# Filling TensorE's waits with unread products at the end of an adaptive-LayerNorm block

## The chip, the cores and the metric

The kernel runs on one core of one Trainium2 chip. The metric is the device time of one execution in microseconds (us), the median of several runs. The engines are TensorE (PE in the profile; its weight loads stand apart as PEld), VectorE (DVE), ScalarE (ACT), GpSimd (POOL) and SyncE (SP), which starts most transfers.

## The reference

One block works on x of 8 x 1024 tokens x 256 features: a modulated LayerNorm, linear attention with a residual and a second LayerNorm, then a modulated LayerNorm, a product with weights and activations quantised in blocks of 32, and a gated residual.

```python
h = _layernorm(x, axis=-1) * (1 + ca) + sa
x = x + ga * _L0_attn_ref(h, Wq, bq, Wk, bk, Wv, bv, Wo, bo, gamma, beta)
h = _layernorm(x, axis=-1) * (1 + cb) + sb
x = x + gb * _L0_ffn_ref(h, weight, bias)

def _L0_attn_ref(x, ...):
    q = jax.nn.elu(q) + 1.0
    k = jax.nn.elu(k) + 1.0
    k = k / jnp.sqrt(jnp.sum(k * k, axis=-1, keepdims=True) + EPS)
    scores = jnp.einsum('bhqd,bhkd->bhqk', q, k)
    attn = jnp.einsum('bhqk,bhkd->bhqd', scores, v)
    ...
def _L0_ffn_ref(x, weight, bias):
    xq, xs = _mx_quantize(x2)
    wq, ws = _mx_quantize(w2)
    out = xd @ wd.T + bias
```

## The kernel before, in words

The tokens are taken in 32 pairs of two 128-token tiles, four pairs to a batch. For each pair the kernel normalises x, transposes it (transpose_x), projects k and q (project_k, project_q) and gathers a 256 x 256 product over the batch in one of two PSUM banks, b_g0 and b_g1 (accumulate_g). Once per batch that sum becomes one matrix (kv_product, m_product, copied out of the bank by ScalarE, which raises m_ready). project_y multiplies q by it. Then the second half of the block follows: DVE and ScalarE normalise, GpSimd scales and shifts (L408, L401), DVE takes the maximum of each block of 32 (L1284) and its inverse, GpSimd quantises (L416) and scales back (L426). TensorE transposes the result into b_tr (transpose_xd, L944), ScalarE copies it out (xd_high, L645), DVE forms its low part (xd_low, L1307), ScalarE puts the bias into b_f (seed_f, L636), TensorE projects it (project_f, recorded at the helper's line L836), and DVE adds the residual (make_res, L1316), after which SyncE stores the pair.

project_f splits its operands into a high and a low part and makes twelve products of 256 columns for the pairs up to 27. For the last four pairs (28 to 31) it makes four products of whole float32 operands, which the trace shows as eight instructions, and needs no low part.

b_f and b_tr are each one bank. So seed_f of a pair waits for make_res of the pair before, and transpose_xd waits until ScalarE or DVE has read the pair before out of b_tr. The quantised pair xd is one buffer too: L426 of a pair waits for transpose_xd of the pair before.

The order of the work on each engine is written out by hand as a list of calls. The drain is the end of these lists: after project_q(31) no work of the first half is left, and TensorE has project_y of 28 to 31 and transpose_xd and project_f of 25 to 31. project_y(31) writes b_g0; b_g1 is last read when ScalarE copies the matrix of batch 7, which raises m_ready to 8. open_bank, run once near the start for b_f, multiplies a 128 x 128 identity (ident_r) by 512 columns of the weights (w_hi[:, 0]) into a bank.

Of the kernel before, what the change touches and what calls it, by code (L numbers as in the profile page):

```python
# [34 lines left out]
def adaln_block(nc, x, wq, bq, wk, bk, wv, bv, wo, bo, gamma, beta, w_ffn, b_ffn, c, wmod, out):  # L35
# [12 lines left out]
    BATCH, SEQ, D = x.shape  # L48
# [20 lines left out]
    with ExitStack() as ctx:  # L69
        def sb(name, shape, dt=F32):  # L70
            return ctx.enter_context(nc.sbuf_tensor(name, shape, dt))

        def sem(name):
            return ctx.enter_context(nc.semaphore(name))
# [73 lines left out]
        ident_r = sb("ident_r", [P, P], F32R)  # L148
# [3 lines left out]
        w_hi = sb("w_hi", [P, DC, 2 * D], F32R)  # L152
# [20 lines left out]
        def bank(name):  # L173
            return ctx.enter_context(nc.psum_tensor(name, [P, 512], F32))

        b_tr, b_q, b_k, b_y, b_s, b_f, b_g0, b_g1 = (
            bank(n) for n in ("b_tr", "b_q", "b_k", "b_y", "b_s", "b_f", "b_g0", "b_g1"))
# [7 lines left out]
        def y_bank(p):  # L185

            return y_banks.get(p, b_y)
# [22 lines left out]
        S = {n: sem(n) for n in names}  # L210
# [542 lines left out]
        def _(pe):  # L753
            mm, tr = nc.tensor.matmul, nc.tensor.transpose
# [79 lines left out]
            def add_to(dst, lhs, rhs, last=False, is_transpose=False):  # L834

                return mm(dst, lhs, rhs, start=False, stop=last, is_transpose=is_transpose, skip_group_check=True)  # L836

            def project(dst, lhs_rhs):

                for j, (lhs, rhs) in enumerate(lhs_rhs):  # L840
                    ins = add_to(dst, lhs, rhs, last=(j == len(lhs_rhs) - 1))
                return ins
# [12 lines left out]
            def project_k(p):  # L855

                k = p % 4
                whole = p < WHOLE
                if whole:
                    pe.wait_ge(loaded["wk"], 16)  # L860
                    pe.wait_ge(S["h_ready"], p + 1)
                else:
                    if p == WHOLE:
                        pe.wait_ge(setup["w_lo"], 1)
                    pe.wait_ge(S["lo_ready"], p - WHOLE + 1)
                pe.wait_ge(S["k_seeded"], p + 1)
                for t in range(PAIR):
                    tok = slice(t * P, (t + 1) * P)
                    if whole:
                        last = project(b_k[:, t * D:(t + 1) * D],  # L870
                                       [(h[:, p % RING, cc, tok], w_in[:, cc, D:2 * D]) for cc in range(DC)])
                        continue
                    last = project(b_k[:, t * D:(t + 1) * D],
                                   [pr for cc in range(DC) for pr in
                                    ((h_hi[:, k, cc, tok], w_hi[:, cc, D:2 * D]),
                                     (h_hi[:, k, cc, tok], w_lo[:, cc, D:2 * D]),
                                     (h_lo[:, k, cc, tok], w_hi[:, cc, D:2 * D]))])
                last.then_inc(S["k_psum"], 1)
# [15 lines left out]
            def project_q(p):  # L894

                k = p % 4
                whole = p < WHOLE
                if whole:
                    pe.wait_ge(loaded["wq"], 16)
                    pe.wait_ge(S["h_ready"], p + 1)  # L900
                else:
                    if p == WHOLE:
                        pe.wait_ge(setup["w_lo"], 1)
                    pe.wait_ge(S["lo_ready"], p - WHOLE + 1)
                pe.wait_ge(S["q_seeded"], p + 1)
                for m in range(DC):
                    f = slice(m * P, (m + 1) * P)
                    if whole:
                        last = project(b_q[:, m * TOK:(m + 1) * TOK], [(w_in[:, cc, f], h[:, p % RING, cc]) for cc in range(DC)])
                        continue  # L910
                    last = project(b_q[:, m * TOK:(m + 1) * TOK],
                                   [pr for cc in range(DC) for pr in
                                    ((w_hi[:, cc, f], h_hi[:, k, cc]),
                                     (w_hi[:, cc, f], h_lo[:, k, cc]),
                                     (w_lo[:, cc, f], h_hi[:, k, cc]))])
                last.then_inc(S["q_psum"], 1)

            def project_y(p):

                b = p // PPB  # L920
                k, kb = p % RING, (p // PPB) % 2
                b_yp = y_bank(p)
                pe.wait_ge(S["h_ready"], p + 1)
                pe.wait_ge(S["m_ready"], b + 1)
                pe.wait_ge(S["q_ready"], p + 1)
                pe.wait_ge(S["y_seeded"], p + 1)
                for t in range(PAIR):
                    tok = slice(t * P, (t + 1) * P)
                    dst = b_yp[:, t * D:(t + 1) * D]
                    for cc in range(DC):  # L930
                        part = b_yp[:, t * D + cc * P:t * D + (cc + 1) * P]
                        add_to(part, h[:, k, cc, tok], ident[:], is_transpose=True)
                    for m in range(DC):
                        last = add_to(dst, q_t[:, p % 4, m, tok], m_sb[:, kb, m], last=(m == DC - 1))
                last.then_inc(S["y_psum"], 1)

            def transpose_xd(p, free=None):

                pe.wait_ge(S["xd_ready"], p + 1)
                if free:  # L940
                    pe.wait_ge(S[free[0]], free[1])
                for cc in range(DC):
                    for t in range(PAIR):
                        last = tr(b_tr[:, cc * TOK + t * P:cc * TOK + (t + 1) * P],  # L944
                                  xd[:, t, cc * P:(cc + 1) * P], ident[:])
                last.then_inc(S["xdt_psum"], 1)

            def project_f(p):

                b = p // PPB  # L950
                kb = (p // PPB) % 2
                whole = p >= NPAIR - PPB
                if whole:
                    pe.wait_ge(S["xd_hi_ready"], p + 1)
                    pe.wait_ge(S["w_gb_ready"], b + 1)
                else:
                    pe.wait_ge(S["xd_lo_ready"], p + 1)
                    pe.wait_ge(S["wg_ready"], b + 1)
                pe.wait_ge(S["f_seeded"], p + 1)
                for t in range(PAIR):  # L960
                    tok = slice(t * P, (t + 1) * P)
                    if whole:
                        last = project(b_f[:, t * D:(t + 1) * D], [(xd_t[:, cc, tok], w_gb[:, cc]) for cc in range(DC)])
                        continue
                    last = project(b_f[:, t * D:(t + 1) * D],
                                   [pr for cc in range(DC) for pr in
                                    ((xd_hi[:, cc, tok], wg_hi[:, kb, cc]),
                                     (xd_hi[:, cc, tok], wg_lo[:, kb, cc]),
                                     (xd_lo[:, cc, tok], wg_hi[:, kb, cc]))])
                last.then_inc(S["f_psum"], 1)  # L970
# [12 lines left out]
            def m_product(b):  # L983

                bb = b % 2
                pe.wait_ge(S["kv_ready"], b + 1)
                if b == 0:
                    pe.wait_ge(loaded["wo"], 16)
                for m in range(DC):
                    last = mm(b_g[bb][:, m * D:(m + 1) * D], kv_t[:, m], wo_sb[:, m], start=(m == 0), stop=True, skip_group_check=True)  # L990
                last.then_inc(S["m_psum"], 1)
# [44 lines left out]
            accumulate_g(29); transpose_xd(23, ("h_ready", 32)); project_y(26); project_f(23); accumulate_g(30)  # L1036
            project_q(29); accumulate_g(31); project_y(27); project_q(30); kv_product(7)
            transpose_xd(24, ("xd_lo_ready", 24)); m_product(7); project_q(31); project_y(28); project_f(24)
            transpose_xd(25, ("xd_lo_ready", 25)); project_y(29); project_f(25); project_y(30)
            transpose_xd(26, ("xd_lo_ready", 26)); project_y(31); project_f(26)  # L1040
            transpose_xd(27, ("xd_lo_ready", 27)); project_f(27); transpose_xd(28, ("xd_lo_ready", 28))
            project_f(28); transpose_xd(29, ("xd_hi_ready", 29)); project_f(29)
            transpose_xd(30, ("xd_hi_ready", 30)); project_f(30); transpose_xd(31, ("xd_hi_ready", 31))
            project_f(31)

        @block.vector
        def _(dve):
# [425 lines left out]
```

## Time and the profile before

| | us |
|---|---|
| median of 3 runs | 375.28 |
| lowest and highest | 373.89, 377.25 |
| the profiled execution | 377.0 |
| its span, first to last instruction | 375.1 |
| TensorE busy | 338.9 (90%) |
| DVE, ScalarE, GpSimd busy | 317.8, 286.6, 284.3 |
| mean granted TensorE clock | 0.981 of full |

Matmuls are pipelined, so the busy time of one reaches over the start of the next. In the drain's rows, "<-" after the idle time names the instruction whose end released the waiting one.

### The profile page before, as it was taken

To read this page: it belongs to the slowest core of one execution; us is meant where nothing else is said; L and a number is where in the kernel's file an instruction comes from. 1 tells how busy PE (TensorE), PEld (TensorE's weight loads), DVE (VectorE), ACT (ScalarE), POOL (GpSimd) and SP (SyncE) were. 2 spreads that over 40 slices of the span, in tenths; PEclk is the share of its full clock that TensorE was granted. 3 is DMA by queue.
4 is the path that set the end of the run, shared out by engine and by line. 5 is a ranking of instruction groups with operands and counts; after the bars stand their busy time and mean duration, and the time that the engine had idled before them with its cause. 6 is when DMAs were issued, how large, how long until landed. Compare 5 with 4: busy or idle time off the path is not lost. (4 is left out here: it accounts for less than half of the span.)

```text
span 375.1 us, 7536 instructions
## 1 busy us (share of the span) xinstructions
PE 338.9 (90%) x2147; PEld 299.6 (80%) x2147; DVE 317.8 (85%) x1059; ACT 286.6 (76%) x592; POOL 284.3 (76%) x257
## 2 busy tenths in 40 slices
PE   1999997899999999999999999999998999885565
PEld 1566876789999998998899889988997999764443
DVE  3479795999999989998999899989998989899731
ACT  2467776888998898989989899889888975744331
POOL 6011365699889798879887988898997886989861
PEclk9999999999999999999999999999999999999858
DMA  7700024201020312131312121312140102010011
GB/s 247 289 0 17 1 57 160 57 30 58 31 98 31 140 59 71 58 123 58 89 58 114 56 73 63 134 58 73 57 140 32 44 29 114 0 57 30 28 56 56
DMA packets 13646, 27.58 MB, mean 74 GB/s; under 512 B 1515, under 2 KB 3870, under 8 KB 13606
## 3 DMA queue, kind: packets, MB, share of 16 engines
q1 hardware_dynamic: 12934, 26.55, 20.9%
q10 hardware_dynamic: 544, 0.52, 0.5%
q8 instruction: 17, 0.28, 0.3%
q14 instruction: 23, 0.19, 0.2%
q0 software_dynamic: 128, 0.03, 0.0%
HBM read 18.66 MB, written 8.45 MB: 72 GB/s over the span
## 5 line engine op out<-in xcount | busy, mean ns | idle before, releaser
L889 PE MATMUL b_g<-kn,xn 128*128 128x256 f32 x256 | 60.8, 380 | 0.0
L836 PE MATMUL b_y<-m_sb,q_t 128*128 128x256 f32 x232 | 59.7, 380 | 0.0
L383 POOL TENSOR_TENSOR kn<-kk,rstd 128x512 f32<-128x512 f32 x32 | 34.0, 1063 | 32.7 <-DVE rstd L1158 32.6
L394 POOL TENSOR_TENSOR late<-xin,bc 128x512 f32<-128x512 f32 x32 | 41.1, 1284 | 18.8 <-DMA bc<-bc_rows 18.2
L889 PEld LDWEIGHTS b_g<-kn,xn 128*128 128x128 f32 x256 | 46.5, 190 | 5.9 <-POOL kn L383 0.6
L518 ACT ACTIVATE late<-late,shift,rstd 128x256 f32<-128x256 f32 x64 | 34.9, 593 | 15.5 <-DVE shift L1165 15.0
L375 POOL TENSOR_TENSOR h_lo<-h,h_hi 128x512 fp32r<-128x512 f32 x28 | 36.0, 1287 | 12.7 <-ACT h_hi L553 12.6
L408 POOL TENSOR_TENSOR late<-late,bc 128x512 f32<-128x512 f32 x32 | 41.0, 1283 | 1.5 <-ACT late L518 1.1
L401 POOL TENSOR_TENSOR late<-late,bc 128x512 f32<-128x512 f32 x32 | 40.9, 1279 | 1.5
L836 PEld LDWEIGHTS b_y<-m_sb,q_t 128*128 128x128 f32 x232 | 39.5, 190 | 3.0
L416 POOL TENSOR_TENSOR t<-late,inv 128x512 fp8e4<-128x512 f32 x32 | 33.7, 1053 | 8.8 <-DVE inv L1292 8.8
L426 POOL TENSOR_TENSOR late<-t,scale 128x512 f32<-128x512 fp8e4 x32 | 33.6, 1049 | 5.3 <-POOL t L416 5.3
L836 PE MATMUL b_f<-wg_hi,xd_hi 128*128 128x256 f32 x112 | 34.0, 304 | 2.7 <-DVE xd_lo L1307 2.5
L836 PE MATMUL b_k<-w_hi,h_hi 128*128 128x256 f32 x112 | 33.9, 303 | 2.5 <-ACT b_k L563 2.0
L518 ACT ACTIVATE xn<-xin,shift,rstd 128x256 f32<-128x256 f32 x64 | 34.7, 591 | 1.0 <-DVE shift L1172 1.0
L836 PE MATMUL b_q<-h_hi,w_hi 128*128 128x256 f32 x112 | 35.2, 314 | 0.0
L541 ACT ACTIVATE h<-b_tr,cs 128x256 f32<-128x256 f32 x64 | 32.4, 558 | 2.4 <-PE b_tr L851 2.3
L1316 DVE TENSOR_TENSOR late<-b_f,late 128x512 f32<-128x512 f32 x32 | 21.8, 681 | 13.5 <-PE b_f L836 13.5
L836 PE MATMUL b_f<-wg_hi,xd_lo 128*128 128x256 f32 x112 | 32.1, 287 | 0.0
L836 PE MATMUL b_f<-wg_lo,xd_hi 128*128 128x256 f32 x112 | 32.1, 287 | 0.0
L836 PE MATMUL b_k<-w_lo,h_hi 128*128 128x256 f32 x112 | 31.6, 282 | 0.0
L836 PE MATMUL b_q<-h_hi,w_lo 128*128 128x256 f32 x112 | 31.5, 281 | 0.0
(174 smaller groups left out, 1063.6 us busy)
## 6 DMA issues: line engine op xcount, KB each, us to landing
xin<-in_L_attn_x_dram SPq DMA_DIRECT2D x32, 256.0 KB, 2.7
out_dram<-late SPq DMA_DIRECT2D x32, 256.0 KB, 2.0
bc<-bc_rows SPq DMA_DIRECT2D x8, 768.0 KB, 4.3
late<-in_L_wmod_dram SPq DMA_DIRECT2D x1, 1024.0 KB, 8.2
v_bc<-v_rows_d SPq DMA_DIRECT2D x8, 128.0 KB, 3.6
late<-in_L_wmod_dram SPq DMA_DIRECT2D x1, 512.0 KB, 5.7
w_in<-in_L_attn_Wk_dram ACTq DMA_DIRECT2D x1, 256.0 KB, 2.7
w_in<-in_L_attn_Wq_dram ACTq DMA_DIRECT2D x1, 256.0 KB, 3.0
```

Source lines behind the costliest of these rows:

```text
L375: g.tensor_tensor(h_lo[:, p % 4], h[:, p % RING], h_hi[:, p % 4].bitcast(F32), ALU.subtract).then_inc(S["lo_ready"], 1)
L383: g.tensor_tensor(kn[:, p % 2].rearrange("p t (h i) -> p (t h) i", i=HD), kk[:, p % 2].rearrange("p (h i) -> p h i", i=HD), rstd[:, (p + C ...
L394: g.tensor_tensor(pair(xs[:, p % 2]), xin[:, p % RING], row(B_SHIFT, p), ALU.add).then_inc(S["xs_ready"], 1)
L401: g.tensor_tensor(pair(h2), pair(h2a), row(B_SB, p), ALU.add).then_inc(S["h2_ready"], 1)
L408: g.tensor_tensor(pair(h2a), pair(xn2), row(B_CB, p), ALU.mult).then_inc(S["h2a_ready"], 1)
L416: g.tensor_tensor(blocks(t8[:]), blocks(h2[:]), inv[:, p % 2].unsqueeze(2).to_broadcast([P, PAIR * NBLK, QBLOCK]), ALU.mult, saturate=Fals ...
L426: g.tensor_tensor(xd[:].rearrange("p t (b i) -> p (t b) i", i=QBLOCK), t8[:].rearrange("p (b i) -> p b i", i=QBLOCK), scale[:, p % 2].unsq ...
L518: last = a.activation(dst[t], source[t], ACT.Identity, bias=shift[:, c % 2, j + t:j + t + 1], scale=rstd[:, c % 2, j + t:j + t + 1])
L541: last = a.activation(h[:, p % RING, cc], b_tr[:, cc * TOK:(cc + 1) * TOK], ACT.Identity, bias=cs[:, kb, C_SA + cc:C_SA + cc + 1], scale=c ...
L836: return mm(dst, lhs, rhs, start=False, stop=last, is_transpose=is_transpose, skip_group_check=True)
L889: last = mm(bank_g[:, m * D:(m + 1) * D], xn[:, p % 4, t, m * P:(m + 1) * P], kn[:, p % 2, t], start=(p % PPB == 0 and t == 0 and m == 0), ...
L1316: v.tensor_tensor(res[:, p % 2].rearrange("p t d -> p (t d)"), b_f[:], x1[:, p % 4].rearrange("p t d -> p (t d)"), ALU.add).then_inc(S["re ...
```

## The change

A helper, keep_clock(n), is added on TensorE. It waits for m_ready of the last batch and issues n products of ident_r with w_hi[:, 0] (512 columns), each with start and stop, into b_g1. It raises no semaphore, and nothing reads b_g1 afterwards. Ten calls in the drain, with n of 8, 7, 9, 4, 1, 5, 4, 3, 1 and 4, issue 46 products. The order of everything else on all engines is the same.

```diff
+            def keep_clock(n):
+
+                pe.wait_ge(S["m_ready"], BATCH)
+                for _ in range(n):
+                    mm(b_g1[:], ident_r[:], w_hi[:, 0], start=True, stop=True)
+
...
-            transpose_xd(25, ("xd_lo_ready", 25)); project_y(29); project_f(25); project_y(30)
-            transpose_xd(26, ("xd_lo_ready", 26)); project_y(31); project_f(26)
-            transpose_xd(27, ("xd_lo_ready", 27)); project_f(27); transpose_xd(28, ("xd_lo_ready", 28))
-            project_f(28); transpose_xd(29, ("xd_hi_ready", 29)); project_f(29)
-            transpose_xd(30, ("xd_hi_ready", 30)); project_f(30); transpose_xd(31, ("xd_hi_ready", 31))
-            project_f(31)
+            transpose_xd(25, ("xd_lo_ready", 25)); project_y(29); project_f(25); project_y(30); keep_clock(8)
+            transpose_xd(26, ("xd_lo_ready", 26)); project_y(31); project_f(26); keep_clock(7)
+            transpose_xd(27, ("xd_lo_ready", 27)); keep_clock(9); project_f(27); keep_clock(4)
+            transpose_xd(28, ("xd_lo_ready", 28)); keep_clock(1); project_f(28); keep_clock(5)
+            transpose_xd(29, ("xd_hi_ready", 29)); keep_clock(4); project_f(29); keep_clock(3)
+            transpose_xd(30, ("xd_hi_ready", 30)); keep_clock(1); project_f(30)
+            transpose_xd(31, ("xd_hi_ready", 31)); keep_clock(4); project_f(31)
```

## Rows read from the trace of the kernel before

**Rows 1.** Windows: PE, PEld, DVE, ACT, POOL busy (count), clock, DMA share, GB/s.

```profile
343.00:347.00 4.00, 0.66 (x4) 0.42 (x4) 3.77 (x17) 1.98 (x4) 4.00 (x4) 1.00 0.17 66
347.00:348.00 1.00, 0.07 (x1) 0.07 (x1) 1.00 (x5) 0.55 (x3) 1.00 (x2) 0.68 0.00 0
348.00:350.00 2.00, 2.00 (x9) 2.00 (x10) 1.29 (x6) 0.61 (x2) 1.86 (x2) 0.50 0.00 0
351.00:357.00 6.00, 2.65 (x12) 1.86 (x12) 4.91 (x18) 1.73 (x5) 4.64 (x5) 1.00 0.12 44
357.00:358.00 1.00, 0.66 (x4) 0.42 (x4) 0.76 (x2) 1.00 (x3) 0.57 (x1) 0.80 0.00 0
358.00:367.00 9.00, 6.90 (x17) 5.26 (x18) 1.72 (x4) 2.00 (x4) 5.95 (x6) 0.50 0.15 58
368.00:372.00 4.00, 2.63 (x14) 1.80 (x11) 0.75 (x2) 1.09 (x2) 0.00 (x0) 1.00 0.17 66
```

**Rows 2.** Timeline of TensorE in the drain: start, duration, instruction, idle before.

```profile
338.70 0.66 PE L944 MATMUL b_tr<-ident,late 128*128 128x128 f32 x4 [2.64 <-POOL late L426]
...
342.58 0.28 PE L836 MATMUL b_f<-wg_lo,xd_hi 128*128 128x256 f32 x1
342.70 0.28 PE L836 MATMUL b_f<-wg_hi,xd_lo 128*128 128x256 f32 x1
345.25 0.66 PE L944 MATMUL b_tr<-ident,late 128*128 128x128 f32 x4 [2.27 <-POOL late L426]
347.93 0.58 PE L836 MATMUL b_f<-wg_hi,xd_hi 128*128 128x256 f32 x1 [2.02 <-DVE xd_lo L1307]
...
350.24 0.41 PE L836 MATMUL b_f<-wg_lo,xd_hi 128*128 128x256 f32 x1
350.45 0.41 PE L836 MATMUL b_f<-wg_hi,xd_lo 128*128 128x256 f32 x1
351.15 0.66 PE L944 MATMUL b_tr<-ident,late 128*128 128x128 f32 x4 [0.28 <-POOL late L426]
352.86 1.99 PE L836 MATMUL b_f<-w_gb,xd_t 128*128 128x256 f32 x8 [1.05 <-ACT xd_t L645]
357.05 0.66 PE L944 MATMUL b_tr<-ident,late 128*128 128x128 f32 x4 [2.20 <-POOL late L426]
359.03 3.75 PE L836 MATMUL b_f<-w_gb,xd_t 128*128 128x256 f32 x8 [1.31 <-ACT b_f L636]
362.57 1.06 PE L944 MATMUL b_tr<-ident,late 128*128 128x128 f32 x4
364.71 3.52 PE L836 MATMUL b_f<-w_gb,xd_t 128*128 128x256 f32 x8 [1.08 <-ACT xd_t L645]
368.07 0.60 PE L944 MATMUL b_tr<-ident,late 128*128 128x128 f32 x4
369.94 1.97 PE L836 MATMUL b_f<-w_gb,xd_t 128*128 128x256 f32 x8 [1.27 <-ACT b_f L636]
```

**Rows 3.** Timeline of TensorE at the opening of b_f.

```profile
73.71 0.40 PE L805 MATMUL b_f<-w_hi,ident_r 128*128 128x512 f32 x1
```

**Rows 4.** Timeline of DVE and GpSimd in the drain.

```profile
350.90 0.69 DVE L1316 TENSOR_TENSOR late<-b_f,late 128x512 f32<-128x512 f32 x1 [1.54 <-PE b_f L836]
351.05 1.27 POOL L408 TENSOR_TENSOR late<-late,bc 128x512 f32<-128x512 f32 x1
...
353.54 1.05 POOL L416 TENSOR_TENSOR t<-late,inv 128x512 fp8e4<-128x512 f32 x1 [1.22 <-DVE inv L1292]
...
360.99 1.05 POOL L426 TENSOR_TENSOR late<-t,scale 128x512 f32<-128x512 fp8e4 x1
...
362.81 0.69 DVE L1316 TENSOR_TENSOR late<-b_f,late 128x512 f32<-128x512 f32 x1 [5.05 <-PE b_f L836]
363.42 0.68 DVE L1284 TENSOR_REDUCE b_s<-late 128x16 f32<-128x512 f32 x1
...
366.06 1.05 POOL L426 TENSOR_TENSOR late<-t,scale 128x512 f32<-128x512 fp8e4 x1 [0.20 <-POOL t L416]
```

## The prediction

> **What bounds the kernel now.** I began with the chain of waits that ended last. It reaches back only into the drain, and at its end TensorE's second projections, DVE's residual sums and the copies between them follow one another. So the drain is one dependent path, and a product in it that takes longer moves the end. The change touches nothing before the drain, so I then read TensorE's timeline from the last batch on [rows 2] against its granted clock [rows 1]. I call the second projection of pair 27 f27, the transposes before it tr27, and so on.
>
> The reader should see two levels in [rows 1]. The clock is 1.00 (2.4 GHz) from 343 to 347 us, while TensorE does only tr27, 0.66 us of work in 4 us. It falls during 347 to 348 us, is 0.50 (1.2 GHz) for 348 to 350 us, and is back at 1.00 from 351 us, after f27 has kept TensorE busy. It falls again during 357 to 358 us, is 0.50 for the nine microseconds to 367 us, and 1.00 again from 368 us, behind f30.
>
> [Rows 2] give the price. The products of f26 start 0.12 us apart (342.58, 342.70), those of f27 0.21 us apart (350.24, 350.45). f28 and f31 run at full clock in 1.99 and 1.97 us; f29 and f30 take 3.75 and 3.52 us for the same eight instructions. Ahead of most transposes and projections TensorE idles 1.0 to 2.7 us; it is 0.28 us ahead of tr28 and nothing ahead of tr30 and tr31, each of which stands behind a projection at half clock. The releasers named are the Pool (GpSimd) product at L426, the ScalarE copies at L645 and L636, and DVE's L1307.
>
> **What the change adds.** 46 products of one form, 128 columns of identity against 512 moving columns, all into b_g1, which nobody reads after the last m_product. project_y(28) already waits for the same value of m_ready, so their wait holds nothing up. What is queued behind them on TensorE is the next tr or f, for which ScalarE and then DVE wait, so a run of fillers is free only as long as it ends before that wait does.
>
> Price of one filler: the same operation stands once in the trace, the opening of b_f, with 0.400 us [rows 3]. A 256-column product of this type takes 0.28 us and starts 0.12 us after its predecessor [rows 2], so 0.16 us of it lies beside the next, and a 512-column one should occupy 0.40 - 0.16 = 0.24 us at full clock, or about 0.43 us at half. The bounds are 0.12 (no dearer than 256 columns) and 0.40 us (no overlap); the nearest row is the identical one, so I take 0.24. By the Trainium skill ("TensorE: Matmul & The Clock Gate", Back-to-back issue gap) a 512-column product alone needs 216 ns and a stream of such load and product pairs 131 ns each; by that the longest run would be 1.9 or 1.2 us instead of 2.2 us. No row here shows a run of that form.
>
> The runs against their waits at full clock [rows 2]:
> Eight before tr26, 1.9 us of a 2.64 us wait. Seven before tr27, 1.7 of 2.27 us. Nine between tr27 and f27, 2.2 us: tr27 starts at 345.25 us and its four take 0.66 us, of which some 0.1 us overlaps, so the run ends at 345.8 + 2.2 = 348.0 us against f27's start at 347.93. This is the one run with no slack; it costs 0 to 0.2 us (1.4 us at 0.40 us each, a gain being excluded because a filler only adds work ahead of f27). Four between f27 and tr28, 1.0 us, into a wait that becomes 1.5 us once f27 is fast. The rest are 1, 5, 4, 3, 1 and 4, at most 1.2 us, into waits that I find below to be at least 0.4 us longer. In the sum I set them all at nothing.
>
> **What the clock gives back.** If the gaps are filled, I expect the clock to stay at 1.00. The trace speaks for it this way: behind the wait of 2.64 us before tr26, f26's products still start 0.12 us apart [rows 2], and the clock fell only behind the two sparsest stretches, 343 to 347 us with 0.66 us of work [rows 1], and the 2.20 us before tr29 with none [rows 2]. With the fillers the thinnest stretch is from f27's end to f28, three microseconds with five fillers and a tr, 1.2 + 0.66 us of work. On what counts as work there is a rule. In 343 to 347 us the only work before the fall was four transposes [rows 1]. The Trainium skill ("TensorE: Matmul & The Clock Gate", Part 4: PE-mode transpose) says that transposes do not count as busy for the full clock in the same way. The trace agrees as far as it goes; by it the thinnest stretch has 1.2 us that counts instead of 1.9. That is a rival, below.
>
> Then step by step, with the clock at 1.00:
> f27 starts at 347.93 us and its twelve products need 11 x 0.12 + 0.28 = 1.6 us: it ends at 349.6 instead of 350.88. DVE's sum for pair 27 began at 350.90 [rows 4] and was idle 1.54 us before, so it moves to 349.65, gain 1.25 us. With it moves DVE's work behind, up to the inverse scales of pair 29. They released Pool's L416 at 353.54 us, after 1.22 us idle; but Pool's own L408 began at 351.05 us and takes 1.27 us, so L416 can start at 352.35: gain 1.2 us, Pool's limit. Pool's next products follow it without a large gap, so tr29 moves from 357.05 to 355.87 and Pool's L426 of pair 30 from 360.99 to 359.8, ending at 360.85.
> f29 follows tr29 by 1.98 us (359.03 - 357.05), so starts at 357.85; it takes 1.99 instead of 3.75 us and ends at 359.85. DVE's sum of pair 29 moves from 362.81 to 359.9: gain 2.9 us.
> From here two paths matter. tr30 can start when Pool is done, 360.9 us. f30 stood 1.90 us behind DVE's sum (364.71 - 362.81), which would give 361.8, and it stands up to 1.71 us behind its own tr (as f28, 352.86 - 351.15, where the seed was late too); the copy alone leaves some 1.4 us, the tr's 0.66 and the copy's 0.60 us plus the hand-over. I take 360.9 + 1.4 = 362.3, and with 1.99 us an end at 364.3.
> tr31 needs Pool's L426 of pair 31. DVE's maximum at L1284 stood 0.61 us behind DVE's sum (363.42 - 362.81) and L426 ended 3.69 us behind that maximum (366.06 + 1.05 - 363.42), so 359.9 + 0.61 + 3.69 = 364.2 us, about when f30 ends. f31 stood 1.87 us behind tr31 (369.94 - 368.07): 366.1 instead of 369.94. **Gain 3.85 us.** The end moves by it too, as f31 was at full clock already.
>
> What is late next is Pool's own work for pairs 29 to 31; that is why of the 1.3 + 1.8 + 1.5 = 4.6 us which f27, f29 and f30 lose by the half clock, only 3.85 come back.
>
> **The sum.** The profiled execution took 377.0 us: span 375.1 and 1.9 around it. 377.0 - 3.85 = 373.15 us. That execution is dearer than the median of the three runs, 375.28 us; they spread from 373.89 to 377.25. I take this spread, 3.4 us, to be mostly how much of the drain an execution spends at half clock, since it is about the size of the gain: others lose less and will gain less, and all should end near the same time. So the median moves from 375.28 to 373.1, or 0.6% less.
>
> **The rivals.**
> *The clock drops once all the same.* Against it: the fillers put work into every gap. For it: the thinnest stretch is only about half filled, and less by the page's rule on transposes. One four-pass projection at half clock costs 3.6 - 2.0 = 1.6 us, part of it under Pool's work: 374.3 to 374.8 us.
> *The profiled execution was dear for another reason than the drain,* and the runs at the median lose the same 3.85 us there. The 373.89 run speaks against it, as it would then go to 370. This gives 375.28 - 3.85 = 371.4 us.
> *Slower: the fillers stand in the way at half clock.* If products that nobody reads do not hold the clock, each run stretches at 0.43 us a filler. After f27's end at 350.9 us four take 1.7 us, so tr28 starts at 352.6; five behind f28 (356.4) reach 358.6 instead of tr29's 357.05, and four behind that tr put f29 at 361, 2 us late; three and one behind f29, and four behind tr31, add some 1.7 us more. 377.0 + 3.7 = 380.7 us. It decides where a run at half clock outlasts its wait, that is from five fillers up (2.15 us against waits of 2.2 us). [Rows 1] speak against it: the clock came back behind dense work twice.
> *The change does nothing:* if executions differed in the drain only by chance and the drain had cover elsewhere, 375 to 377 us. The chain has no cover after 353 us, so I give it little.
>
> **Chances.** Forecast 62% (372.4 to 374.2 us); one drop left 16%; the median moves by all 3.85 us 12%; fillers in the way 4%; no effect or a cost of the tight run of nine 6%. A measurement of this kernel can tell from no change about 1%, so faster means under 371.5 and slower over 379.0 us: faster 13%, mostly the third case; slower 4%. The range takes in the drop that remains and most of the full gain on the median: 371.5 to 375.2 us.
>
> **What the next profile would show.** A granted clock of 1.00 to the end; fillers 0.24 us apart; f27 starting at 347.9 to 348.1 us and ending by 349.8; Pool's L416 of pair 29 at 352.4; f29 and f30 at 2.0 us; f31 at 366.1 us; TensorE busier by about 11 us (46 x 0.24). And the plain runs closer together than before. I am wrong if f27 starts later than 348.3 us, if f28 runs at half clock, or if the median stays over 375.

## The result and the profile after

The changed kernel takes 372.09 us, the median of 6 runs (371.22 to 374.73), against 375.98 us for the kernel before in its 6 runs (373.89 to 380.52). The run of 380.52 us counts as a slow one, and ratios go by the others; without it the median of the kernel before is 375.78 us. The ratio is 0.9883, with a 95% interval of 0.9837 to 0.9929. The profiled execution took 371.73 us with a span of 369.9 us. The mean granted clock over the span is 0.999, where it was 0.981.

The windows of the changed kernel, columns as in [rows 1]:

```profile
343.00:347.00 4.00, 3.33 (x18) 2.47 (x18) 3.87 (x17) 2.53 (x6) 4.00 (x4) 1.00 0.17 66
347.00:348.00 1.00, 1.00 (x11) 1.00 (x10) 0.93 (x4) 0.00 (x0) 0.86 (x2) 1.00 0.00 0
348.00:350.00 2.00, 1.35 (x8) 0.82 (x8) 1.73 (x4) 1.66 (x3) 2.00 (x3) 1.00 0.09 33
351.00:357.00 6.00, 5.31 (x24) 3.98 (x25) 3.08 (x12) 2.60 (x7) 5.43 (x5) 1.00 0.12 44
357.00:358.00 1.00, 1.00 (x6) 0.90 (x5) 0.00 (x0) 0.00 (x0) 0.92 (x2) 1.00 0.06 16
358.00:367.00 9.00, 7.47 (x34) 5.09 (x33) 2.68 (x6) 2.29 (x4) 3.57 (x4) 1.00 0.15 58
```

The clock reads 1.00 in every stretch in which it had read 0.50 to 0.80. TensorE's busy time in the first window went from 0.66 to 3.33 us; that is nine fillers and the start of f27. Next, TensorE's timeline, the counterpart of [rows 2]:

```profile
343.86 0.66 PE L950 MATMUL b_tr<-ident,late 128*128 128x128 f32 x4 [0.67 <-POOL late L426]
344.27 2.35 PE L842 MATMUL b_g<-w_hi,ident_r 128*128 128x512 f32 x9
346.54 0.39 PE L836 MATMUL b_f<-wg_hi,xd_hi 128*128 128x256 f32 x1
...
349.81 0.66 PE L950 MATMUL b_tr<-ident,late 128*128 128x128 f32 x4 [0.65 <-POOL late L426]
...
354.47 0.66 PE L950 MATMUL b_tr<-ident,late 128*128 128x128 f32 x4 [0.15 <-POOL late L426]
...
356.45 1.97 PE L836 MATMUL b_f<-w_gb,xd_t 128*128 128x256 f32 x8 [0.38 <-ACT b_f L636]
...
360.88 1.99 PE L836 MATMUL b_f<-w_gb,xd_t 128*128 128x256 f32 x8 [0.46 <-ACT xd_t L645]
362.80 0.66 PE L950 MATMUL b_tr<-ident,late 128*128 128x128 f32 x4
...
364.73 1.97 PE L836 MATMUL b_f<-w_gb,xd_t 128*128 128x256 f32 x8 [0.34 <-ACT b_f L636]
```

Nine fillers take 2.35 us, of which the last one is 0.40: they start (2.35 - 0.40) / 8 = 0.244 us apart. f29 and f30 take 1.97 and 1.99 us, where they took 3.75 and 3.52 [rows 2]. The waits are still there, only shorter: 0.67 us before tr27, 0.65 before tr28, 0.15 before tr29. Before tr31 there is none: f30 ends at 362.87 us. The rows of DVE and GpSimd, as in [rows 4], with DVE's low part of pair 27 ahead of them (the same instructions at lines moved by 7 on DVE):

```profile
345.80 0.68 DVE L1314 TENSOR_TENSOR xd_lo<-b_tr,xd_hi 128x512 fp32r<-128x512 f32 x1
...
348.27 0.69 DVE L1323 TENSOR_TENSOR late<-b_f,late 128x512 f32<-128x512 f32 x1 [0.30 <-PE b_f L836]
...
350.95 1.04 POOL L416 TENSOR_TENSOR t<-late,inv 128x512 fp8e4<-128x512 f32 x1
...
358.45 0.69 DVE L1323 TENSOR_TENSOR late<-b_f,late 128x512 f32<-128x512 f32 x1 [3.26 <-PE b_f L836]
...
366.73 0.69 DVE L1323 TENSOR_TENSOR late<-b_f,late 128x512 f32<-128x512 f32 x1 [3.13 <-PE b_f L836]
```

DVE's low part ends at 346.48 us and f27 starts at 346.54, 0.06 us later; before it started 0.05 us behind it. The run of nine ended just in time.

Counted from the start of tr27, the steps stand as follows:

| us from tr27's start | before | predicted | after |
|---|---|---|---|
| f27 starts | 2.68 | 2.7 | 2.68 |
| DVE's sum of pair 27 | 5.65 | 4.40 | 4.41 |
| Pool's L416 of pair 29 | 8.29 | 7.10 | 7.09 |
| tr29 | 11.80 | 10.62 | 10.61 |
| f29 | 13.78 | 12.60 | 12.59 |
| DVE's sum of pair 29 | 17.56 | 14.65 | 14.59 |
| f30 | 19.46 | 17.05 | 17.02 |
| tr31 | 22.82 | 18.95 | 18.94 |
| f31 | 24.69 | 20.85 | 20.87 |

Below, "the drain" is the time from the start of tr27 to the start of the last residual sum on DVE: 371.94 - 345.25 = 26.69 us before and 366.73 - 343.86 = 22.87 us after, a difference of 3.82 us. The last sum of the kernel before:

```profile
371.94 0.69 DVE L1316 TENSOR_TENSOR late<-b_f,late 128x512 f32<-128x512 f32 x1 [2.98 <-PE b_f L836]
```

The spans differ by 5.2 us, though. The other 1.4 us are there at the start of tr26 already (338.70 us before, 337.27 us after), ahead of which the change puts only its first eight fillers. The start of TensorE's work in the kernel before:

```profile
8.35 3.55 PE L767 MATMUL b_y<-silu_t,late 128*128 128x8 f32 x16 [5.07 <-DMA late<-in_L_wmod_dram]
...
14.88 3.58 PE L774 MATMUL b_y<-late,silu_t 128*8 128x256 f32 x8
18.39 2.61 PE L836 MATMUL b_k<-w_in,h 128*128 128x256 f32 x8
```

and in the changed kernel:

```profile
7.88 3.55 PE L767 MATMUL b_y<-silu_t,late 128*128 128x8 f32 x16 [4.73 <-DMA late<-in_L_wmod_dram]
...
14.40 3.41 PE L774 MATMUL b_y<-late,silu_t 128*8 128x256 f32 x8
17.75 1.99 PE L836 MATMUL b_k<-w_in,h 128*128 128x256 f32 x8
```

The load of the modulation weights released TensorE 0.47 us earlier, and the eight products of L836 took 1.99 instead of 2.61 us, the eight of L774 3.41 instead of 3.58. So the stage ends at 19.74 instead of 21.00 us, which is 1.26 us of the 1.4. In these two executions products of 256 columns stand some 0.45 us apart around 15 us and 0.25 us apart a few microseconds later. I take this for half clock at the start, for longer in the one execution than in the other. The granted clock of the profile reads 1.00 there all the same, so it is inferred from the products' own spacing.

### The profile page after: what moved, and what is told of

Its sections match the earlier page's. It is cut to its first block and busy times, and to the rows that moved or that the text cites. A ratio compares the mean times of both kernels' runs of the same rounds, so it can differ in the third digit from the quotient of the medians.

```text
span 369.9 us, 7628 instructions
## 1 busy us (share of the span) xinstructions
PE 344.1 (93%) x2193; PEld 303.3 (82%) x2193; DVE 317.7 (86%) x1059; ACT 286.7 (77%) x592; POOL 284.5 (77%) x257
## 5 line engine op out<-in xcount | busy, mean ns | idle before, releaser
L836 PE MATMUL b_y<-m_sb,q_t 128*128 128x256 f32 x232 | 59.7, 380 | 0.0
L408 POOL TENSOR_TENSOR late<-late,bc 128x512 f32<-128x512 f32 x32 | 41.2, 1286 | 1.9 <-ACT late L518 1.5
L836 PEld LDWEIGHTS b_y<-m_sb,q_t 128*128 128x128 f32 x232 | 39.6, 190 | 3.0
L416 POOL TENSOR_TENSOR t<-late,inv 128x512 fp8e4<-128x512 f32 x32 | 33.7, 1052 | 6.3 <-DVE inv L1299 6.2
L836 PE MATMUL b_k<-w_hi,h_hi 128*128 128x256 f32 x112 | 34.0, 304 | 3.6 <-ACT b_k L563 2.1
L836 PE MATMUL b_q<-h_hi,w_hi 128*128 128x256 f32 x112 | 35.2, 314 | 0.0
L836 PE MATMUL b_f<-wg_hi,xd_hi 128*128 128x256 f32 x112 | 33.5, 299 | 0.4 <-DVE xd_lo L1314 0.3
L836 PE MATMUL b_f<-wg_hi,xd_lo 128*128 128x256 f32 x112 | 31.6, 282 | 0.0
L836 PE MATMUL b_f<-wg_lo,xd_hi 128*128 128x256 f32 x112 | 31.6, 282 | 0.0
L836 PE MATMUL b_q<-h_hi,w_lo 128*128 128x256 f32 x112 | 31.6, 282 | 0.0
L836 PE MATMUL b_k<-w_lo,h_hi 128*128 128x256 f32 x112 | 31.5, 281 | 0.0
L836 PE MATMUL b_k<-w_hi,h_lo 128*128 128x256 f32 x112 | 31.5, 281 | 0.0
```

The costliest lines, as they stand in the source:

```text
L408: g.tensor_tensor(pair(h2a), pair(xn2), row(B_CB, p), ALU.mult).then_inc(S["h2a_ready"], 1)
L416: g.tensor_tensor(blocks(t8[:]), blocks(h2[:]), inv[:, p % 2].unsqueeze(2).to_broadcast([P, PAIR * NBLK, QBLOCK]), ALU.mult, saturate=Fals ...
```

## The experiments

Each kernel was compared with runs of the kernel before on the same chip. Its ratio goes by those.

| kernel | median, us (runs) | ratio to before | drain, us |
|---|---|---|---|
| the change, again | 372.08 (4) | 0.9874 (0.9820 to 0.9927) | 22.88 |
| early_only | 374.33 (10) | 0.9952 (0.9918 to 0.9986) | 26.05 |
| late_only | 374.63 (10) | 0.9966 (0.9928 to 1.0005) | 24.04 |
| as_transposes | 371.57 (4) | 0.9877 (0.9843 to 0.9912) | 22.83 |
| doubled | 378.00 (10) | 1.0042 (1.0005 to 1.0078) | 26.24 |
| short_fillers | 376.20 (10) | 0.9985 (0.9944 to 1.0026) | 26.66 |
| half_fillers | 373.15 (4) | 0.9899 (0.9829 to 0.9970) | 22.85 |
| start_filled | 370.71 (4) | 0.9839 (0.9776 to 0.9902) | 22.86 |
| two_banks | 370.98 (4) | 0.9859 (0.9796 to 0.9921) | 22.19 |
| both | 368.60 (4) | 0.9807 (0.9753 to 0.9860) | 22.19 |
| start_only | 374.70 (10) | 0.9939 (0.9907 to 0.9971) | 26.95 |

The first question was whether all of the gain is the clock, and which fillers carry it.

**early_only** keeps three calls:

```diff
-            transpose_xd(27, ...); keep_clock(9); project_f(27); keep_clock(4)
-            transpose_xd(28, ...); keep_clock(1); project_f(28); keep_clock(5)
+            transpose_xd(27, ...); keep_clock(9); project_f(27); keep_clock(0)
+            transpose_xd(28, ...); keep_clock(0); project_f(28); keep_clock(0)
...
```

> Only the three runs ahead of f27 stay (8, 7 and 9 fillers); the seven later ones are left out. I measure the drain from the start of tr27 to the start of the last residual sum on DVE: 26.7 us before, 22.9 us with all fillers. If the gain is the clock alone, step by step as predicted, f27 runs in 1.7 us and brings 1.2 us (Pool's limit), and the clock falls again before f29 as it did before, since that gap is open again: a drain of about 25.5 us and 0.3% less time than before. Rival: one fall, once avoided, is avoided for good, and the early runs alone bring 22.9 us.

TensorE's projections f29, f30 and f31 in the profile of early_only:

```profile
355.78 3.64 PE L836 MATMUL b_f<-w_gb,xd_t 128*128 128x256 f32 x8 [1.30 <-ACT b_f L636]
...
361.40 1.97 PE L836 MATMUL b_f<-w_gb,xd_t 128*128 128x256 f32 x8 [1.54 <-ACT xd_t L645]
...
365.74 3.49 PE L836 MATMUL b_f<-w_gb,xd_t 128*128 128x256 f32 x8 [1.27 <-ACT b_f L636]
```

f29 fell to half (3.64 us), f30 was at full again, and f31 fell a second time (3.49 us), which it had not done in the profiled execution of before. The drain was 26.05 us, half a microsecond over the 25.5 expected. f27's gain came (DVE's sum of pair 27 is 4.41 us behind tr27, as in the change) and f30's at full clock beside it, and f31 lost 1.5 us of the two. A fall once avoided is not avoided for good; the later gaps need fillers of their own.

**late_only** is the complement (0, 0, 0, then 4, 1, 5, 4, 3, 1, 4).

> The runs ahead of f27 are left out; 4, 1, 5, 4, 3, 1 and 4 stay. Clock alone: it falls during tr27's gap, f27 takes 2.9 us at half clock, four fillers behind it cost 0.43 us each but f27 and they keep TensorE busy, so that the clock comes back and stays: f29 and f30 at 2.0 us, a drain of about 24.2 us. Rival, fillers in the way at half clock: tr28 1 to 1.5 us later and with it f28, a drain of 25 us or more, up to no gain over before.

Its windows, and behind them TensorE's rows of the four fillers behind f27, of tr28, f29 and f30:

```profile
346.00:351.00 5.00, 4.19 (x16) 3.93 (x17) 3.37 (x12) 2.00 (x5) 4.86 (x5) 0.50 0.00 0
351.00:353.00 2.00, 1.74 (x7) 1.03 (x6) 1.79 (x8) 0.73 (x2) 0.80 (x2) 0.60 0.35 131
353.00:367.00 14.00, 12.43 (x57) 9.29 (x58) 5.14 (x16) 4.79 (x10) 9.35 (x9) 1.00 0.15 56
```

```profile
349.51 1.91 PE L842 MATMUL b_g<-w_hi,ident_r 128*128 128x512 f32 x4
351.21 1.06 PE L950 MATMUL b_tr<-ident,late 128*128 128x128 f32 x4
...
357.88 1.97 PE L836 MATMUL b_f<-w_gb,xd_t 128*128 128x256 f32 x8 [0.38 <-ACT b_f L636]
...
362.30 1.99 PE L836 MATMUL b_f<-w_gb,xd_t 128*128 128x256 f32 x8 [0.45 <-ACT xd_t L645]
```

The clock is at 0.50 from 346 us on and 1.00 from 353 to 367 us, and the fillers after f27 pass partly at half clock. f29 and f30 run in 1.97 and 1.99 us. The drain is 24.04 us against the 24.2 expected. So the later seven runs are worth 2.65 us here (26.69 - 24.04), and the first three, added to them, another 1.17 us. The rival, fillers in the way, was right in its first step and wrong in the end: the four fillers at half clock took 1.91 us, and tr28 started 7.09 us behind tr27 instead of 5.90 [rows 2], with f28 1.2 us later as well. But tr29 stood 11.84 us behind tr27, where it had stood 11.80, so the delay of pair 28 was taken up by the wait before tr29. On the whole time the gain of this kernel is not clear of noise (interval up to 1.0005).

**doubled** has every n twice as large.

> Every run twice as long (92 fillers of 0.244 us). The clock stays at full. Fillers that outlast their wait delay what stands behind them: 0.9, 1.0, 2.2, 0.2, 0, 0.8, 0.6, 0.3, 0 and 0.6 us over the waits as the changed kernel shows them, 6.6 us in all, of which the first 1.9 lie ahead of tr27. The drain from tr27 on becomes 22.9 + 4.7 = 27.6 us at most, the whole time 4 to 6.6 us over the change, so 1% or so over its price and near or above the kernel before. If waits behind the fillers are hidden by other engines' work, it is less: 25 us.

```profile
344.76 0.60 PE L950 MATMUL b_tr<-ident,late 128*128 128x128 f32 x4
345.11 4.44 PE L842 MATMUL b_g<-w_hi,ident_r 128*128 128x512 f32 x18
349.39 0.29 PE L836 MATMUL b_f<-wg_hi,xd_hi 128*128 128x256 f32 x1
```

```profile
343.00:371.00 28.00, 27.51 (x135) 22.07 (x133) 13.17 (x44) 9.83 (x20) 18.03 (x16) 1.00 0.13 47
```

Eighteen fillers take 4.44 us, and f27 starts 4.63 us behind tr27 instead of 2.68. The clock is 1.00 throughout the drain, and yet the kernel is no faster than the kernel before (378.0 us, ratio 1.0042, interval 1.0005 to 1.0078). The profiled execution, one of the quick ones with 375.91 us, has a span 4.3 us longer than the change's: 3.4 us in the drain (4.7 at most were expected) and 0.9 ahead of tr27 (1.9 expected). The medians differ by 5.9 us, within the 4 to 6.6 expected, but part of that is not the fillers' length: the five executions with a mean clock of 0.999 or 1.000 took 375.91 to 377.55 us, the five with 0.995 took 378.46 to 379.41. The nine further fillers before f27, of 2.2 us, delayed it by 1.95 us: there a filler that outlasts its wait costs nearly its full time.

**as_transposes** changes what a filler is:

```diff
                 for _ in range(n):
-                    mm(b_g1[:], ident_r[:], w_hi[:, 0], start=True, stop=True)
+                    for k in range(2):
+                        tr(b_g1[:, k * P:(k + 1) * P], ident[:], ident[:])
```

> Each filler is two transposes of the 128 by 128 identity into b_g1 instead of one product of 512 columns, which take about the same time together. If transposes keep the clock as products do, nothing changes against the change: 22.9 us of drain, no fall. If they do not, the clock falls before f27 and before f29 as in the kernel before, the fillers run at half clock and take twice their time: a drain of 27 to 30 us and a time at or over that of the kernel before.

```profile
343.00:367.00 24.00, 19.60 (x126) 16.19 (x126) 13.21 (x45) 9.58 (x20) 17.27 (x16) 1.00 0.14 51
```

```profile
343.88 2.13 PE L843 MATMUL b_g<-ident 128*128 128x128 f32 x18
...
355.94 1.96 PE L836 MATMUL b_f<-w_gb,xd_t 128*128 128x256 f32 x8 [0.44 <-ACT b_f L636]
```

92 transposes hold the clock as well as 46 products do, and the time is the same (22.83 us of drain; all four executions between 371.13 and 371.94 us). So transposes count for the full clock here.

The second question was how much work the gaps need.

**short_fillers** keeps all 46 and cuts their columns:

```diff
-                    mm(b_g1[:], ident_r[:], w_hi[:, 0], start=True, stop=True)
+                    mm(b_g1[:, 0:P], ident_r[:], w_hi[:, 0, 0:P], start=True, stop=True)
```

> The same 46 fillers, but of 128 columns instead of 512, so about 0.06 to 0.08 us each and 3 us in all instead of 11. If a few products anywhere in a gap are enough to hold the clock, the drain stays at 22.9 us. If the amount of work in the gap decides, the gap before f27 holds 1.2 us of filler and tr and the later ones 0.3 us, and the clock falls in at least one of them: 24 to 26.7 us of drain, and no gain or a small one over the kernel before.

```profile
337.00:339.00 2.00, 2.00 (x8) 1.91 (x9) 1.87 (x8) 0.93 (x2) 1.72 (x2) 0.50 0.00 0
...
343.00:347.00 4.00, 2.09 (x18) 1.81 (x17) 3.87 (x17) 2.26 (x5) 3.45 (x4) 1.00 0.17 66
347.00:350.00 3.00, 2.56 (x12) 2.56 (x13) 1.80 (x7) 1.36 (x4) 2.86 (x3) 0.50 0.00 0
...
357.00:358.00 1.00, 0.84 (x7) 0.65 (x4) 0.28 (x1) 1.00 (x3) 1.00 (x2) 0.63 0.00 0
358.00:364.00 6.00, 5.26 (x16) 4.36 (x16) 1.60 (x4) 1.26 (x3) 3.48 (x3) 0.50 0.13 51
```

```profile
364.38 1.99 PE L836 MATMUL b_f<-w_gb,xd_t 128*128 128x256 f32 x8 [0.58 <-ACT xd_t L645]
```

The clock falls at 347 and again in 357 to 358 us, as in [rows 1], and the whole gain is gone: 26.66 us of drain, ratio 0.9985. That the drain is so close to the 26.69 us of before is in part chance, for the falls are not all the same. One more came behind the wait before tr26 (0.50 in 337 to 339 us), and f27 started 3.49 instead of 2.68 us behind tr27; f30, on the other hand, ran at full clock (1.99 us, where it took 3.52). The price of a filler was expected too low: the nine before f27 took 1.20 us, so they stand about 0.115 us apart and not 0.06 to 0.08.

**half_fillers** keeps the full size and takes n of 4, 4, 4, 2, 1, 2, 2, 2, 1 and 2.

> Full-size fillers, about half as many (4, 4, 4, 2, 1, 2, 2, 2, 1, 2). If the amount of work decides and the change has it in reserve, the clock holds and the time is that of the change, 22.9 us of drain; if the change sits near the edge, some executions lose f27 or f29 to half clock and the time lies 1 to 2 us higher, with a wider spread.

```profile
65.00:70.00 5.00, 4.99 (x21) 4.13 (x21) 3.10 (x12) 4.66 (x9) 4.47 (x4) 0.66 0.36 107
...
343.00:368.00 25.00, 17.06 (x83) 11.90 (x81) 14.12 (x48) 9.57 (x20) 18.77 (x17) 1.00 0.14 52
```

The clock holds with half the fillers, to the end of the drain; the drain is 22.85 us. In this execution the change has work in reserve. The ratio 0.9899 and its wide interval can't be told from the change's, but the sign expected of a change near the edge, 1 to 2 us more and a wider spread, is there too: the median is 1.1 us above that of the change's repetition, and the four executions run from 370.81 to 375.63 us. The one trace does not put it down to the drain. Its mean clock is 0.995, and the fall lies far ahead of all fillers, between 65 and 70 us (0.66), in work that this kernel shares with the change.

**again** is the change unaltered.

> The change itself once more, unaltered, as the measure for the kernels beside it. 371.5 to 372.5 us, drain 22.9 us. The drain's two readings of why executions of the kernel before spread over several us (the drain's clock alone, or something earlier too) differ here: if it is the drain alone, no execution with a mean clock of 1.00 in the drain should be above 373 us.

372.08 us and 22.88 us of drain. Its four executions ran from 371.70 to 373.01 us, so the bound of 373 us was missed by 0.01. The first six runs of the change had one of 374.73 us. Something other than the drain's clock moves executions as well; half_fillers shows one such thing, a fall at 65 us, and the start another.

The third question was therefore the start. **start_filled** adds 20 transposes:

```diff
             last.then_inc(setup["c_psum"], 1)
+            for _ in range(20):
+                tr(b_g1[:, 0:P], ident[:], ident[:])
```

> The change, and 20 transposes of the identity into b_g1 ahead of the modulation columns, where TensorE waits 4.7 to 5.1 us for a load. The trace shows products of 256 columns 0.45 us apart there and a copy of the same kind at 0.25 us from 22 us on, so TensorE runs at half clock until 18 to 20 us though the granted clock reads 1.00. If the start filler brings the full clock forward to 7 to 10 us, the stretch from 8 to 18 us shrinks by 3 to 4 us on TensorE, of which DVE and ScalarE, who wait there for TensorE for 3.2 and 3.3 us, pass on 1.5 to 3.5 us: 368.5 to 370.5 us. Rival: the loads and DVE bound the start, and less than 0.5 us comes back; or 20 at half clock last past the load (over 4.7 us) and cost up to 1 us.

In the profiled execution of this kernel the transposes ended 0.97 us before the load and the products of L774 still took 3.58 us, so the full clock did not come, and it took 372.87 us. The other three took 370.98, 370.43 and 369.36 us; the median, 370.71, is just above the 368.5 to 370.5 expected. The interval overlaps the change's, and the one trace has a gap between the filler and the load. So the next kernels take 26.

**start_only** puts 26 transposes at the start of the kernel before, with nothing in the drain.

> The kernel before with the 26 transposes at the start alone, the drain untouched. If the start filler is worth 1 to 3 us by itself, the ratio to the kernel before is 0.992 to 0.997, and this and the change are two independent gains. If the gain seen with 20 transposes was chance among four executions, the ratio is 1.00.

374.7 us, ratio 0.9939 (0.9907 to 0.9971), with ten runs: about 2 us lie in the start, apart from the drain. Its drain, 26.95 us in the profiled execution, is close to that of before. The row of the sixteen products of L767, which stand at L769 here:

```profile
8.43 1.92 PE L769 MATMUL b_y<-silu_t,late 128*128 128x8 f32 x16
```

They took 1.92 instead of 3.55 us. The clock then reads 0.50 from 12 to 18 us, the products of L774 take 3.58 us as before, and the eight of L836 end at 19.28 instead of 21.00 us.

**two_banks** is the change with the projections of pairs 29 and 31 in b_k:

```diff
+        def f_bank(p):
+
+            return b_k if p in (NPAIR - 3, NPAIR - 1) else b_f
...
-                if reused(p, 1):
+                if p > NPAIR - 3:
+                    act.wait_ge(S["res_ready"], p - 1)
+                elif p == NPAIR - 3:
+                    act.wait_ge(S["x1_ready"], p)
+                elif reused(p, 1):
                     act.wait_ge(S["res_ready"], p)
...
-            ... seed_f(28); xd_high(28); logs(39); guesses(39); normalised_x1(31)
-            xd_high(29); seed_f(29); seed_f(30); xd_high(30); xd_high(31); seed_f(31)
+            ... seed_f(28); xd_high(28); seed_f(29); logs(39); guesses(39); normalised_x1(31)
+            xd_high(29); seed_f(30); xd_high(30); seed_f(31); xd_high(31)
...
```

> The change, with the projections of pairs 29 and 31 in b_k, free by then, so that ScalarE puts their bias in place before the residual sum of the pair before is done. In the changed kernel the bias copy released f29 and f31, each some 0.6 us behind the copy out of b_tr. If that is what bounds f31, the drain goes from 22.9 to about 22.3 us and the time falls by 0.6 us, too little for the whole time to show. Rival: Pool's chain takes it back and f31 moves by less than 0.2 us.

```profile
364.51 0.60 PE L958 MATMUL b_tr<-ident,late 128*128 128x128 f32 x4
...
365.88 1.91 PE L844 MATMUL b_k<-w_gb,xd_t 128*128 128x256 f32 x8
```

f31 starts 1.37 us behind tr31 instead of 1.93, and the drain is 22.19 us, 0.68 less than the change's. On the whole time the effect can't be told from the change's: 370.98 us, with 372.73 in the profiled execution.

**both** joins two_banks and the 26 transposes.

> The same with 26 transposes ahead of the modulation columns instead of 20 (none in the change), so that TensorE is busy nearly up to the arrival of the load. If the full clock can be brought forward there, products of 256 columns stand 0.25 us apart before 18 us in most executions and the median is 369 to 370.5 us, the lowest of all; if the start is bound by the loads or the clock does not come, it is 371.5 us, as the two banks alone.

```profile
8.33 1.96 PE L777 MATMUL b_y<-silu_t,late 128*128 128x8 f32 x16
...
13.03 3.04 PE L784 MATMUL b_y<-late,silu_t 128*8 128x256 f32 x8
```

```profile
8.00:12.00 4.00, 3.36 (x24) 2.87 (x22) 3.39 (x19) 2.94 (x10) 0.00 (x0) 1.00 1.03 397
12.00:14.00 2.00, 2.00 (x7) 1.07 (x8) 1.58 (x5) 1.16 (x4) 0.00 (x0) 0.50 1.08 372
...
16.00:20.00 4.00, 3.81 (x18) 2.72 (x18) 3.76 (x9) 1.60 (x3) 0.00 (x0) 1.00 0.13 51
```

The sixteen small products of L767 (L777 here) take 1.96 us where they took 3.55, and the next two stages follow sooner. The clock falls at 12 us, behind these small products and a wait, and is back before 16 us. 368.60 us (368.07 to 369.93), ratio 0.9807 (0.9753 to 0.9860), a little under the 369 to 370.5 us expected: faster than the kernel before and, by the four runs each, than the change (371.70 to 373.01 in its repetition).

## Why the prediction was right, and where it was off

The drain went step by step as worked out; the table above has no step off by more than 0.06 us. Its terms:

The gain of the clock was put at 3.85 us and is 3.82. That it is the clock is shown, not only argued: f29 and f30 take 2.0 us in the change, where the clock reads 1.00, and 3.75 and 3.52 us before, where it reads 0.50; the same 46 fillers cut to a quarter of their columns don't hold the clock and bring nothing (26.66 us of drain), and two transposes in place of a product hold it and bring everything (22.83).

The price of a filler, 0.24 us, is 0.244. The tight run of nine, for which up to 0.2 us was allowed, cost 0.01 us. Pool's product L408 was named as the limit behind f27, and L416 of pair 29 moved by 1.20 us, as predicted, where f27 itself had gained 1.24.

The rivals: the clock did not drop in the profiled execution. One of the six executions has a mean clock of 0.995 and took 374.73 us, so a fall in it, in the drain or elsewhere, is not excluded; a fall of that kind stands at 65 us in the trace of half_fillers. Fillers in the way is a real mechanism: double the number delayed every step from f27 on, and in late_only the change's own number, at half clock, delayed tr28 and f28 by 1.2 us, as this rival had it, but the wait that stood before tr29 took that up. The rival's text puts the edge at five fillers, and its own sum has four already late; four at half clock were late.

The prediction weighed the rule of the Trainium skill ("TensorE: Matmul & The Clock Gate", Part 4: PE-mode transpose) that transposes do not count as busy in the same way. The trace of before could not refuse it; as_transposes does: its fillers are transposes alone, and the clock reads 1.00 throughout the drain. So the thinnest stretch was less thin than that rule makes it, and the rival of one remaining fall rested in part on a reason that does not hold.

The term that was mis-sized is the base of the sum. The profiled execution of before was taken as it stood, 377.0 us, with all that is above the median put down to the drain ("I take this spread, 3.4 us, to be mostly how much of the drain an execution spends at half clock"). The part before tr27 was 1.4 us slower there than in the profiled execution of the change, with 0.47 us in the load's arrival and 0.8 us in products at half clock at the start. So 373.1 us was 1.0 us too high. The rival by which the median moves by all of the 3.85 us (371.4 us) was nearer to the truth than the forecast's own 2.2 us: the medians of the six runs each differ by 3.89 us (3.69 without the run of 380.52). Its reason, that part of the profiled execution's excess was not the drain, fits the 1.4 us; but only the two profiled executions can be compared, and no trace shows a run of the kernel before at its median. How far the executions drew closer together stays open: 3.5 us between the extremes instead of 6.6, but without the run of 380.52 it was 3.4 before. The clock has its share in the spread of the kernel before. In the experiments' runs of it, the five with a mean clock of 0.986 took 373.46 to 374.79 us, and four with 0.973 took 377.15 to 379.75. How much of this is the drain the mean clock doesn't say.

"TensorE busier by about 11 us" was wrong: 344.1 against 338.9 us, 5.2 more. The 46 fillers add 11.2, but projections at full clock are shorter (4.6 us for f27, f29 and f30, and more at tr30 and the start), which the prediction had itself counted as gain and left out here.

## What to carry to other kernels

Read TensorE's granted clock beside its timeline wherever a dependent chain has gaps: a projection at half clock on the path costs nearly its full duration again, and products that nobody reads, put into waits that are there anyway, take it back. Size each run from its wait at full clock and with room to spare: half the number held the clock in the drain here as the full number did, double the number cost more than the clock brought (4.3 us against 3.8). Before taking one profiled execution as the base of a forecast, ask how far the part that the change leaves alone varies between executions: here it differed by more than a third of the gain.

## What was not expected of the hardware

Transposes of a 128 by 128 identity hold the full clock as products of 512 columns do (1.00 from 343 to 367 us in as_transposes), while half as many products of 128 columns did not (0.50 in 347 to 350 us in short_fillers).

The granted clock of the profile reads 1.00 in the first 18 us of the kernel before and of the change, although the products' times point to half clock: 3.55 us for the sixteen of L767 against 1.92 (start_only) and 1.96 us (both) once transposes had run ahead of them. In those two kernels the clock column shows the fall that follows, 0.50 from 12 us on, so a 1.00 at the start of a trace is to be checked against the products' spacing. Filling that start alone gave a ratio of 0.9939, about half of what the fillers in the drain gave (0.9874 and 0.9883).
